# Rotary attention: values from 32x32 blocks of probabilities, laid out by tokens, divided after the product

**Profile.** One profiled execution on the slowest core, in us unless ns is written; L12 is line 12 of the kernel. 1 busy time (PEld: TensorE's weight loads), 2 busy tenths in 40 slices (PEclk: granted clock), 3 DMA queues, 4 the chain that ended last, 5 costly groups with the idle time before them and its releaser, 6 DMA issues. The chain is left out here.

```text
span 1308.4 us, 23749 instructions; the slowest of 8 cores (1288.0 to 1308.4 us)
## 1 busy us (share of the span) xinstructions
PE 955.0 (73%) x9292; PEld 791.5 (60%) x9292; DVE 795.8 (61%) x2157; ACT 414.8 (32%) x935; POOL 275.4 (21%) x287
## 2 busy tenths in 40 slices
PE   3167775481499916887788789997788997984639
PEld 1035554271499914666566479996655887964527
DVE  1563789865043326999489749984837864116763
ACT  1143765421122201343322155443226433221011
POOL 0011444422300046544100104441311310000000
PEclk9666876585699956889799699998767785975557
DMA  7206000004300093000000000000000007000000
GB/s 191 67 7 172 1 2 1 1 26 180 109 22 22 20 213 92 12 2 3 1 1 1 1 1 2 2 1 1 1 1 1 1 1 228 1 1 3 5 1 7
DMA packets 23079, 45.88 MB, mean 35 GB/s; under 512 B 7506, under 2 KB 18759, under 8 KB 22167
## 3 DMA queue, kind: packets, MB, share of 16 engines
q1 hardware_dynamic: 21432, 41.21, 11.5%
q0 software_dynamic: 1536, 3.15, 0.8%
HBM read 37.27 MB, written 7.08 MB: 34 GB/s over the span
## 5 line engine op out<-in xcount | busy, mean ns | idle before, releaser
L2018 DVE STREAM_TRANSPOSE a_probs_blocks<-a_scores 32x384 f32<-32x384 f32 x128 | 72.9, 569 | 9.0 <-POOL a_scores L1898 7.5
L635 PE MATMUL psum<-f_xt_slot,f_slot_w 97*128 97x128 f32 (+1 forms) x552 | 67.4, 279 | 0.0
L635 PEld LDWEIGHTS psum<-f_xt_slot,f_slot_w 97*128 97x128 f32 (+1 forms) x552 | 65.4, 195 | 0.5 <-ACT f_xt_slot L666 0.5
L1915 PE MATMUL psum<-a_w,a_xt 97*128 97x384 f32 (+3 forms) x128 | 48.1, 535 | 8.9 <-DVE a_probs_blocks L2052 8.0
L701 DVE TENSOR_TENSOR f_y<-psum,f0b_w 128x192 f32<-128x192 f32 x23 | 8.2, 358 | 67.6 <-PE psum L647 67.6
L647 PE MATMUL psum<-f_slot_w,f_hidden 128*128 128x192 f32 x276 | 48.5, 326 | 0.0
L881 DVE BATCH_NORM_STATS2 bn_stats<-residual 128x6 f32<-128x192 f32 x100 | 35.9, 360 | 19.5 <-POOL residual L1174 16.4
L366 PE MATMUL psum<-f_xt,f_w 97*128 97x256 f32 (+1 forms) x168 | 47.2, 435 | 0.5 <-PEq L1073 0.5
L1926 PE MATMUL psum<-identity,a_qn 128*128 128x128 f32 x96 | 20.4, 370 | 36.1 <-POOL a_qn L1888 36.1
L1915 PEld LDWEIGHTS psum<-a_w,a_xt 96*128 96x128 f32 (+1 forms) x128 | 29.5, 250 | 26.8 <-issue 21.3
L1224 PE MATMUL psum<-a_w,a_xt 97*128 97x384 f32 (+3 forms) x128 | 45.2, 508 | 0.0
(11 more groups left out here) (511 smaller groups left out, 2601.5 us busy)
## 6 DMA issues: line engine op xcount, KB each, us to landing
f0a_w<-in_f0a_w SPq DMA_DIRECT2D x1, 5376.0 KB, 25.2
f0b_w<-in_f0b_w SPq DMA_DIRECT2D x1, 5376.0 KB, 17.4
tok_x<-in_tok_x SPq DMA_DIRECT2D x4, 896.0 KB, 11.5
f_w<-in_f_w SPq DMA_DIRECT2D x1, 3584.0 KB
f2late_w<-in_f2late_w SPq DMA_DIRECT2D x1, 3072.0 KB, 12.2
routed_x<-zeros SPq DMA_DIRECT2D x1, 2208.0 KB, 8.6
routed_y<-f_y SPq DMA_DIRECT2D x23, 96.0 KB, 1.6
f_x_sorted<-routed_x SPq DMA_DIRECT2D x2, 768.0 KB, 7.2
```

What stands on the lines that cost most here:

```text
L635: last = pe.matmul(ps[:, 2 + 2 * (s % 2) + f // HALF, f % HALF * P:(f % HALF + 1) * P], w1s[0:r, s % RING, c, f * P:(f + 1) * P], XT[0:r, ...
L1915: last = pe.matmul(ps[:, bank, 0:cols.stop - cols.start], xt[0:r, c, t * P:(t + 1) * P], w["w"][0:r, c, cols], start=(c == 0), stop=(c == ...
L2018: last = dve.transpose(PT[out_rows, t % 2, :, rows], SC[rows, t % 3, :, 32 * c:32 * c + 32])
```

**Starting point.**

| what | before |
|---|---|
| time, median of 3 (lowest to highest) | 1301.02 us (1293.2 to 1303.1) |
| the profiled execution's own time | 1310.16 us |
| its span (slowest core, core 2) | 1308.4 us |
| spans of the 8 cores | 1288.0 to 1308.4 us |
| mean granted TensorE clock of the 8 cores | 0.773 to 0.809 |
| busy share of the span: PE, PEld, DVE, ACT, POOL | 73%, 60%, 61%, 32%, 21% |
| first and last product of q, k and v (L1224) | start at 484.9 and 600.2 us |
| first and last product of the values (L1245) | start at 518.6 and 625.4 us |

**Computes.**

```
qkv = (x @ qkv_w.T + qkv_b).reshape(B, S, 3, 12, 16)
q, k = rope(q), rope(k)
scores  = einsum("bhqd,bhkd->bhqk", q, k) / sqrt(16)
weights = softmax(scores, axis=-1)
context = einsum("bhqk,bhkd->bhqd", weights, v)
return context.reshape(B, S, 192) @ proj_w.T + proj_b
```

**Change tried.** The exponentials are transposed undivided, by one VectorE transpose of the whole tile, which turns each 32x32 square in place. The values are 48 products a tile (12 heads, 4 blocks of tokens) of a 32x32 square with 17 columns of V, the 17th a column of ones, so that each token's sum stands beside its 16 values in PSUM. VectorE takes the reciprocal of the sums and multiplies the values by it. TensorE transposes the result in two halves of 96 columns, and ScalarE copies these out for the projection, which has two products a tile in place of three. The reduction of the sums on VectorE and the division on GpSimd are gone. The q, k, v and projection products run over 128 rows in place of 96 and 97 (128 for the projection before), with weights padded by zeros. In each round from lag 8 on TensorE has one more product, of the identity with 512 columns, whose result nobody reads (`keep_busy`, of one matmul). QK has two buffers. The stages' order and lags are new, and the last lag is 22 in place of 21.

```diff
-                def divide(t):
-                    pool.wait_ge(inverse_ready.sem, inverse_ready.after(t + 1))
-                    s = SC[:, t % 3, :, :]
-                    pool.tensor_tensor(s, s, total[:, t % 2, :].unsqueeze(2).broadcast_to([P, HEADS, 32]), ALU.mult).then_inc(divided.sem, 1)
...
-                            last = pe.matmul(dst, XT[0:r, t % 2, c, :], w["w"][0:r, c, cols], start=(c == 0), stop=(c == NC - 1))
+                            last = pe.matmul(dst, XT[:, t % 2, c, :], w["w"][:, c, cols], start=(c == 0), stop=(c == NC - 1))
                     last.then_inc(qkv_in.sem, 1)
+
+                def stay_busy(t):
+                    if t >= 1:
+                        pe.wait_ge(turned_in.sem, turned_in.after(t))
+                    keep_busy(k, pe, 1, 1)
...
                     for h in range(HEADS):
-                        g, j = h // 4, h % 4
-                        last = pe.matmul(ps[32 * j:32 * j + 32, 4, g * P:(g + 1) * P], V[:, t % 5, h, :], PB[:, t % 2, h, :], start=True, stop=True)
+                        for b in range(B):
+                            rows = slice(32 * b, 32 * b + 32)
+                            last = pe.matmul(ps[rows, 4, VW * h:VW * (h + 1)], PT[rows, t % 2, h, :], V[rows, t % 5, h, :], start=True, stop=True)
                     last.then_inc(pv_in.sem, 1)
+
+                def turn_out(t):
+                    pe.wait_ge(o_ready.sem, o_ready.after(t + 1))
+                    for c in range(NC):
+                        last = pe.transpose(ps[0:C, 4, (2 + c) * P:(3 + c) * P], O[:, t % 2, 6 * c:6 * c + 6, :].rearrange("p h d -> p (h d)"), k.ident[:, :])
+                    last.then_inc(o_turned.sem, 1)
...
-                    for g in range(3):
-                        last = pe.matmul(ps[:, 6, 0:D], OT[:, t % 2, g, :], w["wo"][:, g, :], start=(g == 0), stop=(g == 2))
+                    for c in range(NC):
+                        last = pe.matmul(ps[:, 6, 0:D], OT[:, t % 2, c, :], w["wo"][:, c, :], start=(c == 0), stop=(c == NC - 1))
...
-                in_stages(k, (10, scores), (7, turn), (19, lambda t: then.turn(pe, t)), (8, qkv), (13, project),
-                          (20, lambda t: then.values(pe, t)), (12, values))
+                in_stages(k, (11, scores), (13, values), (14, project), (7, turn), (20, lambda t: then.turn(pe, t)),
+                          (21, lambda t: then.values(pe, t)), (8, stay_busy), (13, turn_out), (8, qkv))
...
-                def sums(t):
-                    dve.wait_ge(exped.sem, exped.after(t + 1))
-                    if t >= 2:
-                        dve.wait_ge(divided.sem, divided.after(t - 1))
-                    k.dve(dve, dve.tensor_reduce(total[:, t % 2, :], SC[:, t % 3, :, :], AX.X, ALU.add))
-                    dve.reciprocal(total[:, t % 2, :], total[:, t % 2, :]).then_inc(inverse_ready.sem, 1)
-
                 def turn_probs(t):
-                    dve.wait_ge(divided.sem, divided.after(t + 1))
+                    dve.wait_ge(exped.sem, exped.after(t + 1))
                     if t >= 2:
                         dve.wait_ge(pv_in.sem, pv_in.after(t - 1))
-                    for b in range(B):
-                        rows = slice(32 * b, 32 * b + 32)
-                        last = dve.transpose(PB[rows, t % 2, :, rows], SC[rows, t % 3, :, :])
-                    last.then_inc(probs_ready.sem, 1)
+                    dve.transpose(PT[:, t % 2, :, :].rearrange("p h m -> p (h m)"), SC[:, t % 3, :, :].rearrange("p h m -> p (h m)")).then_inc(probs_ready.sem, 1)
+
+                def normalise_out(t):
+                    dve.wait_ge(pv_in.sem, pv_in.after(t + 1))
+                    if t >= 2:
+                        dve.wait_ge(o_turned.sem, o_turned.after(t - 1))
+                    o = ps[:, 4, 0:HEADS * VW].rearrange("p (h v) -> p h v", v=VW)
+                    k.dve(dve, dve.reciprocal(total[:, :], o[:, :, 16]))
+                    dve.tensor_tensor(O[:, t % 2, :, :], o[:, :, 0:16], total[:, :].unsqueeze(2).broadcast_to([P, HEADS, 16]), ALU.mult).then_inc(o_ready.sem, 1)
...
-                in_stages(k, (11, sums), (12, turn_probs), (3, by_fours(lambda g: norm.invert(dve, g))),
-                          (14, by_fours(lambda g: then.norm.invert(dve, g))), (9, turn_qk), (10, shift), (8, rotate), (13, add), (2, note_rows),
-                          (21, by_fours(lambda g: then.scores(dve, g))))
+                in_stages(k, (9, rotate), (12, turn_probs), (13, normalise_out), (11, shift), (3, by_fours(lambda g: norm.invert(dve, g))),
+                          (15, by_fours(lambda g: then.norm.invert(dve, g))), (10, turn_qk), (14, add), (2, note_rows),
+                          (22, by_fours(lambda g: then.scores(dve, g))))
```

More of the change, by code:

```diff
@@ L1135, in rotary_attention @@
         sb = lambda name, shape: mem.enter_context(nc.sbuf_tensor(f"a1_{name}", shape, F32))
-        XN, XT = sb("xn", [P, 2, D]), sb("xt", [C + 1, 2, NC, P])
+        XN, XT = sb("xn", [P, 2, D]), sb("xt", [P, 2, NC, P])
         by_cos, by_sin = sb("by_cos", [P, 2, 2 * D]), sb("by_sin", [P, 2, 2 * D])
[L1138 to L1142, removed]
+        QK, QKT = sb("qk", [P, 2, 2 * HEADS, HP]), sb("qk_t", [P, 2, 2 * HEADS, HP])
+        VW = 17
+        V, SC, PT = sb("v", [P, 5, HEADS, VW]), sb("scores", [P, 3, HEADS, 32]), sb("probs_t", [P, 2, HEADS, 32])
+        top, total = sb("top", [P, HEADS]), sb("total", [P, HEADS])
+        O, OT = sb("o", [P, 2, HEADS, 16]), sb("o_t", [P, 2, NC, P])
         norm = GroupNorm(k, "a")
@@ L1150, in rotary_attention @@
         scores_in, shifted, exped = k.count("a_scores_in"), k.count("a_shifted"), k.count("a_exped")
-        inverse_ready, divided = k.count("a_inverse_ready"), k.count("a_divided")
         probs_ready, pv_in = k.count("a_probs_ready"), k.count("a_pv_in")
+        o_ready, o_turned = k.count("a_o_ready"), k.count("a_o_turned")
         ot_ready, out_in, added = k.count("a_ot_ready"), k.count("a_out_in"), k.count("a_added")
@@ L1177, in _ @@
                     take(t)
[L1178 to L1182, removed]
+                pool.memset(QK[:, :, :, :], 0.0)
+                pool.memset(V[:, :, :, 16:VW], 1.0).then_inc(zeros_ready.sem, 1)
                 pool.wait_ge(zeros_ready.sem, zeros_ready.after(1))
@@ L1192, in rotate @@
                     pool.wait_ge(turned_in.sem, turned_in.after(t + 1))
-                    if t >= 1:
-                        pool.wait_ge(qkt_ready.sem, qkt_ready.after(t))
-                    pool.tensor_tensor(QK[:, :, 0:16], heads(by_cos[:, t % 2, :]), heads(by_sin[:, t % 2, :]), ALU.add).then_inc(rotated.sem, 1)
-                def divide(t):
-                    pool.wait_ge(inverse_ready.sem, inverse_ready.after(t + 1))
-                    s = SC[:, t % 3, :, :]
-                    pool.tensor_tensor(s, s, total[:, t % 2, :].unsqueeze(2).broadcast_to([P, HEADS, 32]), ALU.mult).then_inc(divided.sem, 1)
-                in_stages(k, (2, add_rows), (0, lambda t: take(t) if t >= 4 else None), (11, divide), (6, normalise), (8, rotate),
-                          (18, lambda t: then.normalise(pool, t)))
+                    if t >= 2:
+                        pool.wait_ge(qkt_ready.sem, qkt_ready.after(t - 1))
+                    pool.tensor_tensor(QK[:, t % 2, :, 0:16], heads(by_cos[:, t % 2, :]), heads(by_sin[:, t % 2, :]), ALU.add).then_inc(rotated.sem, 1)
+                in_stages(k, (2, add_rows), (0, lambda t: take(t) if t >= 4 else None), (6, normalise), (9, rotate),
+                          (19, lambda t: then.normalise(pool, t)))
             @block.tensor
@@ L1222, in qkv @@
                         for c in range(NC):
-                            r = C + 1 - c
-                            last = pe.matmul(dst, XT[0:r, t % 2, c, :], w["w"][0:r, c, cols], start=(c == 0), stop=(c == NC - 1))
+                            last = pe.matmul(dst, XT[:, t % 2, c, :], w["w"][:, c, cols], start=(c == 0), stop=(c == NC - 1))
                     last.then_inc(qkv_in.sem, 1)
+                def stay_busy(t):
+                    if t >= 1:
+                        pe.wait_ge(turned_in.sem, turned_in.after(t))
+                    keep_busy(k, pe, 1, 1)
                 def scores(t):
@@ L1280, in spread_out @@
                 def spread_out(t):
-                    act.wait_ge(pv_in.sem, pv_in.after(t + 1))
+                    act.wait_ge(o_turned.sem, o_turned.after(t + 1))
                     if t >= 2:
                         act.wait_ge(out_in.sem, out_in.after(t - 1))
-                    act.copy(OT[:, t % 2, :, :], ps[:, 4, 0:3 * P]).then_inc(ot_ready.sem, 1)
+                    act.copy(OT[0:C, t % 2, :, :], ps[0:C, 4, 2 * P:4 * P]).then_inc(ot_ready.sem, 1)
                 act.wait_ge(zeros_ready.sem, zeros_ready.after(1))
                 act.wait_ge(fixed_ready.sem, fixed_ready.after(1))
-                in_stages(k, (7, spread_x), (19, lambda t: then.spread(act, t)), (8, values), (10, exps),
```

(42 more changed lines are left out.)

**Predicted.** VectorE set the pace and TensorE would come next, at 7.0 us a tile against 7.1: 2 us gained over 16 tiles, perhaps 6 us from the clock, 2 to 5 us lost to one more lag; 1296 us, range 1279 to 1312 us.

**Effect.** Run time went up by 0.77%.

| what | before | after |
|---|---|---|
| time, median of 15 runs each (lowest to highest) | 1301.02 us (1290.86 to 1307.69) | 1308.94 us (1303.74 to 1326.84) |
| ratio after to before, 95% interval | | 1.0077 [1.0046, 1.0109] |
| the profiled execution's own time | 1310.16 us | 1303.98 us |
| its span | 1308.4 us | 1302.0 us |
| from the end of the stage before the function to the end of its stretch, median of 8 cores | 179.4 us | 189.9 us |

The change made the kernel slower by 0.8%.

What follows compares the result with a forecast made beforehand.

Steps and rivals of the forecast that it cites:

- VectorE stops being the bound: On VectorE, three of four transposes and the sums' reduction go, a multiplication comes: about 1.9 us of 7.1 a tile less.
- A round of 7.0 us on TensorE: TensorE's work per tile, 6.0 + 0.9 + 0.15 + 0.26 - 0.35 us, nearly the old 7.1: 2 us gained over 16 tiles.
- The unread product's cost: On TensorE, the product of 512 columns that nobody reads adds about 0.9 us a tile.
- The clock that should hold 1.00: A TensorE that hardly waits should hold clock 1.00, old stretch 0.79, above all in the first rounds: perhaps 6 us gained.
- One more lag, put at 2 to 5 us: The additional lag in the stages costs one filling round, 2 to 5 us.
- The strongest way to the other side: Clock does not rise: 7.0 us at 0.85 takes 8.2 us a tile, 17 us in all, 1318 us; slower by over 1%: 0.13.

**Why the prediction was wrong.**

The forecast was 1296 us with 1279 to 1312 us as the range, and a TensorE that takes over the pace from VectorE at nearly the old speed. The measured time lies in the range, but on the other side of the kernel before: the kernel came out 0.8% slower, at 1308.94 us. The step that failed is TensorE's round, "7.0 us a tile, nearly the old 7.1: a gain of 2 us over 16 tiles". It counted TensorE's work and had no term for the instructions themselves, for which TensorE stood still 16.8 us per core.

**VectorE stops being the bound: right.** The prediction took 1.9 us a tile off it, and by the lines of VectorE it was 1.85 us. From 580 to 600 us its busy share fell from 19.27 of 20 us to 12.95. TensorE's idle time between the first value product and the last, without the stops told below, fell from 19.9 to 3.7 us (mean of 8 cores).

**A round of 7.0 us on TensorE: right where nothing disturbs it, wrong as the pace.** The sum of work for one tile was 7.0 us; two rounds without a gap took 6.85 and 6.93 us. But the stretch from the first value product to the last, 15 rounds, took 115.6 us, 7.7 us a round, against 106.6 us before.

**The main cause of the miss is that missing term.** The values became 48 small products in place of 12 larger ones, placed directly behind the scores' 48. In these 96 products TensorE takes 192 matmuls and 192 weight loads in about 2 us. Its code comes in blocks of 16,384 bytes, and 9 to 11 times per core TensorE stood still, waiting for no data, 16.8 us in all (median of 8 cores), where the kernel before has no such stop in this stretch. Nearly every one ended 2.2 to 2.9 us after a transfer of such a block had begun. Three runs bear this out. With the same instructions in another order, the values some 3 us behind the scores, the stops fell to 4.6 us, the 115.6 us to 102.7 us, and the time to 1299.45 us, which can't be told from that of before (ratio 1.0018 [0.9989, 1.0048]). With only a 0.9 us product moved in between, the stops fell to 9.7 us, though the time can't be told from that of the changed kernel. And with 48 unread small products added to the scores of the kernel before, and nothing else, 16.5 us of stops appeared there, and the time rose to 1317.16 us (ratio 1.0150 [1.0076, 1.0224]), to which the added products' own work contributes too.

The balance of the stretch from first to last value product, in means of 8 cores: +16.8 us of stops, -16.2 us of TensorE's other idle time (19.9 to 3.7 us), and +9.0 us that its matmul records fill, with the added work and a lower clock in them; together +9.6 us.

The kernel before had such stops elsewhere, 7 to 9 per core over 0.5 us in the fourth layer's attention, where 48 products of a 32x32 square with one column follow one another. Its trace could have hinted at the missing term.

The Trainium skill has this mechanism in "Runtime: NRT & Kernel Launch", section "Instruction fetch mechanics": an engine's instructions are streamed in 16 KiB blocks of 256 while it runs, and crossing from one to the next is, as it says, "mostly hidden". The trace agrees on the block, with transfers of 16,384 bytes and stops spaced by multiples of 126.5 pairs of records; for a run of small products the measurement goes against "hidden", with 9 to 11 stops of 16.8 us in all. That section also gives TensorE 128 KiB of instruction memory, by an estimate from its figures eight such blocks, and further down speaks of only two; no run here measures how far ahead TensorE fetches.

**The unread product's cost: right in size at full clock, and a necessary part of the loss.** It was put at 0.9 us a round. Taking it out alone left the stops as they were (16.1 us) but shortened the stretch by 6.9 us, and the time came to a ratio of 0.9974 [0.9938, 1.0009]. So the added work and the stops together fill more than the time that VectorE gave back; taking either away brings the kernel back to where it was. Taking both away brought no gain that can be told from noise (1.0018 [0.9968, 1.0067]): against the other order alone, the stops grew again from 4.6 to 7.9 us and the clock fell from 0.94 to 0.90. Which of the two costs the whole program more isn't shown.

**The clock that should hold 1.00: it rose in the first rounds and fell later.** The prediction hoped for 6 us from it, above all in the first rounds. From the function's first product on TensorE to the first value product the granted clock was 0.81, against 0.61 before (medians; every core of the new profile lies above every core of the old), and without the unread product 0.72. So it came partly as forecast, through the unread product at least in part; but the first value product stood 54.8 us behind the end of the stage before in place of 57.5 us, and with 54 to 58 us and 55 to 59 us over the cores even these 2.7 us are not clear. From the first to the last value product the clock was 0.87, against 0.90 before. There it fell behind the stops: of its 44 falls on all cores 40 began within 2 us of the end of one, and the unread product took 1.02 us in the rounds ahead of one stop and 1.92 us right behind it. With the stops mostly gone through the other order the clock was 0.94.

**One more lag, put at 2 to 5 us: not shown.** The added round lies ahead of the first value product, which has a lag of 13 in place of 12, and that part didn't get longer. Behind the last value product both kernels have nine more lags; that this part took 18.3 us, 2.4 us more than before, is not the added round.

**The strongest way to the other side** said that the clock would not rise, that a round would take 8.2 us and the kernel 1318 us. A round took 7.7 us, but it was the stops, 1.1 us of it, that took it beyond the sum of 7.0 us, and the lower clock came behind them.

What stays open: why the kernel in the other order isn't faster than before although its stretch is 3.9 us shorter (102.7 against 106.6 us). Part is seen: in the last rounds the clock falls to 0.50 on most cores, and the part behind the last value product takes 23.6 us, against 15.9 us before. The same 23.6 us came with that order when the unread product was out too, so the order is the likelier reason. No run took that fall away.

**What to carry to other kernels.**

Count instructions as well as time, and look for such stops in the trace of the kernel as it is, when a few large products are split into many small ones: here 48 products of 32 rows took about 1 us, yet 96 of them in a row are 384 instructions, 1.5 blocks of 16,384 bytes, and code did not arrive at that rate. Gaps in the middle of one line that end with no engine and no semaphore awaited, spaced by whole blocks of code, are the mark of it, and setting the runs of small products apart with larger work between them is the first thing to try. When the engine that sets the pace is relieved, add up the next engine's round as it will then be, its idle time included, before counting on the gain.

**What the runs showed of the hardware.**

That TensorE can run dry of instructions in straight code was not expected: 16.8 us per core in this stretch, in stops of up to 2.3 us on the core that is shown above. A stop costs more than its own length: the 512-column product behind one took 1.92 us in place of 1.02 us, and 40 of the 44 falls of the granted clock in the stretch began within 2 us of the end of a stop. And a product that does nothing need not cost its time: with the small products set apart, the stretch was 102.7 us with it (102 to 105 us over the cores) and 103.8 us without it (100 to 108 us), which can't be told apart.
